# Macaron layer with a delta-rule recurrence: GpSimd's share of the recurrence moved to ScalarE and VectorE

## The edit

GpSimd does nothing in the recurrence. Its three copies go to ScalarE, with the mask left out of them. The mask is put on earlier, when the products K Q' leave PSUM: VectorE now evicts them (ScalarE did) and multiplies with the triangle. The addition of the running average goes to VectorE. VectorE makes Q after the third state step instead of the fourth, and ScalarE makes P after Q instead of Q after P. TensorE's output projection moves from before the third state product to the end of the iteration, and the residual and its statistics follow one iteration later.

```diff
-            def keep_first(o):
-
-                if not (isinstance(o, int) and o < 1):
-                    pool.wait_ge(sem("uw_done"), o)
-                g.tensor_copy(T1, TM[:, ds(o * 8, 8), :]).then_inc(sem("first_kept"), 1)
-                g.tensor_copy(VK1, VKA[:, ds(o * 8, 8), 0:64]).then_inc(sem("first_kept"), 1)
-
-            def keep_second(o, r):
-
-                if not (isinstance(o, int) and o < 2):
-                    pool.wait_ge(sem("chain_done"), o * 4 - 4)
-                g.tensor_tensor(KA[r], VKA[:, ds(o * 8, 8), CH:96], triu[:, :].unsqueeze(1).to_broadcast([P, 8, 64]), ALU.mult).then_inc(sem("second_kept"), 1)
-
-            def mixed(o, r):
-
-                pool.wait_ge(sem("od_ready"), o + 3)
-                if not (isinstance(o, int) and o < 2):
-                    pool.wait_ge(sem("osq_ready"), o + 1)
-                    pool.wait_ge(sem("on_ready"), o + 2)
-                g.tensor_tensor(both(om[r]), both(od[r]), EM[:, :, ds(o * P, P)], ALU.add).then_inc(sem("mixed_ready"), 1)
-
-            def iteration(i, r):
-                if runs(i, -1):
-                    keep_second(i + 1, 1 - r)
-                if runs(i, -2):
-                    keep_first(i + 2)
-                if runs(i, 1):
-                    mixed(i - 1, 1 - r)
-            pool.wait_ge(sem("tt_ready"), SG)
-            pool.wait_ge(sem("a_copied"), 4 * SG)
-            keep_first(0)
-            keep_second(0, 0)
-            keep_first(1)
-            for i in range(4):
-                iteration(i, i % 2)
-            with pool.Fori(2, NO // 2 - 1) as j:
-                iteration(j * 2, 0)
-                iteration(j * 2 + 1, 1)
-            iteration(NO - 2, 0)
-            iteration(NO - 1, 1)
-            pool.sem_inc(sem("first_kept"), 2)
-            pool.sem_inc(sem("second_kept"), 1)
-            iteration(NO, 0)
+            pool.wait_ge(sem("first_kept"), 2 * NO)
...
                 norms(i - 2, r)
-                proj_out(i - 3, 1 - r)
                 states_part(i, r, 2)
                 inputs_part(i, r, 3)
                 mq(i + 1, 1 - r)
                 states_part(i, r, 3)
                 inputs_part(i + 1, 1 - r, 0)
+                proj_out(i - 3, 1 - r)
...
                     got = chunks(ps[6 + n % 2][:, :], 64)
                     a(AG[:, 8 * n:8 * n + 8, :], got[:, :, 0:CH], ACT.Copy).then_inc(sem("g_copied"), 1)
-                    a(VKA[:, ds(s * M + 8 * n, 8), 64:96], got[:, :, CH:64], ACT.Copy).then_inc(sem("a_copied"), 1)
...
+            def keep_first(o):
+
+                if not (isinstance(o, int) and o < 1):
+                    act.wait_ge(sem("uw_done"), o)
+                a(T1, TM[:, ds(o * 8, 8), :], ACT.Copy).then_inc(sem("first_kept"), 1)
+                a(VK1, VKA[:, ds(o * 8, 8), 0:64], ACT.Copy).then_inc(sem("first_kept"), 1)
+
+            def keep_second(o, r):
+
+                if not (isinstance(o, int) and o < 2):
+                    act.wait_ge(sem("chain_done"), o * 4 - 4)
+                a(KA[r], VKA[:, ds(o * 8, 8), CH:96], ACT.Copy).then_inc(sem("second_kept"), 1)
...
             def take_p(o, r):
                 act.wait_ge(sem("mq_done"), o + 1)
+                act.wait_ge(sem("q_ready"), o + 1)
                 if not (isinstance(o, int) and o < 2):
                     act.wait_ge(sem("chain_done"), o * 4 - 4)
...
+                if runs(i, -1):
+                    keep_second(i + 1, 1 - r)
                 if not isinstance(i, int) or i < NO:
                     take_uw(i + 1, 1 - r)
-                if runs(i, 1):
-                    square(i - 1, 1 - r)
+                if runs(i, -2):
+                    keep_first(i + 2)
                 if runs(i, 2):
                     rms(i - 2, r)
                 if runs(i, -1):
                     take_p(i + 1, 1 - r)
+                if runs(i, 1):
+                    square(i - 1, 1 - r)
...
+            act.wait_ge(sem("tt_ready"), SG)
+            act.wait_ge(sem("a_copied"), 4 * SG)
+            act.wait_ge(sem("v_scaled"), SG)
+            keep_first(0)
+            keep_second(0, 0)
             take_uw(0, 0)
+            keep_first(1)
             take_p(0, 0)
...
+            def masked_products(s):
+
+                for n in range(M // 8):
+                    dve.wait_ge(sem("g_copied"), 4 * s + n + 1)
+                    v.tensor_tensor(VKA[:, ds(s * M + 8 * n, 8), 64:96], chunks(ps[6 + n % 2][:, :], 64)[:, :, CH:64],
+                                    triu[:, CH:].unsqueeze(1).to_broadcast([P, 8, CH]), ALU.mult).then_inc(sem("a_copied"), 1)
+
             def solve(s):
                 span_br2 = br2[:, ds(s * M, M)]
-                dve.wait_ge(sem("g_copied"), 4 * s + 4)
+                masked_products(s)
...
             def take_q(o, r):
                 dve.wait_ge(sem("mq_done"), o + 1)
-                dve.wait_ge(sem("p_ready"), o + 1)
                 v.tensor_tensor(PQs[r][:, :, CH:64], QN[:, ds(o * 8, 8), :], chunks(ps[1][:, :], 64)[:, :, CH:64],
                                 ALU.subtract).then_inc(sem("q_ready"), 1)
...
+            def mixed(o, r):
+
+                dve.wait_ge(sem("od_ready"), o + 3)
+                if not (isinstance(o, int) and o < 2):
+                    dve.wait_ge(sem("osq_ready"), o + 1)
+                    dve.wait_ge(sem("on_ready"), o + 2)
+                v.tensor_tensor(both(om[r]), both(od[r]), EM[:, :, ds(o * P, P)], ALU.add).then_inc(sem("mixed_ready"), 1)
...
                     if k == 0 and runs(i, 1):
                         gated_output(i - 1, 1 - r)
-                    if k == 2 and runs(i, 3):
-                        residual(i - 3)
+                        mixed(i - 1, 1 - r)
+                    if k == 1 and runs(i, 4):
+                        residual(i - 4)
                     if k == 2 and runs(i, 2):
                         scaled(i - 2, r)
-                if runs(i, -1):
-                    take_q(i + 1, 1 - r)
-                if runs(i, 3):
-                    next_stats(i - 3)
+                    if k == 2 and runs(i, -1):
+                        take_q(i + 1, 1 - r)
+                    if k == 3 and runs(i, 4):
+                        next_stats(i - 4)
```

More of the change, by code:

```diff
@@ L501, in _ @@
             ffn_consts(1)
-            TM = TT[:, 0:NO * 8 * CH].rearrange("p (m d) -> p m d", d=CH)
-            def keep_first(o):
-                if not (isinstance(o, int) and o < 1):
-                    pool.wait_ge(sem("uw_done"), o)
-                g.tensor_copy(T1, TM[:, ds(o * 8, 8), :]).then_inc(sem("first_kept"), 1)
-                g.tensor_copy(VK1, VKA[:, ds(o * 8, 8), 0:64]).then_inc(sem("first_kept"), 1)
-            def keep_second(o, r):
-                if not (isinstance(o, int) and o < 2):
-                    pool.wait_ge(sem("chain_done"), o * 4 - 4)
-                g.tensor_tensor(KA[r], VKA[:, ds(o * 8, 8), CH:96], triu[:, :].unsqueeze(1).to_broadcast([P, 8, 64]), ALU.mult).then_inc(sem("second_kept"), 1)
-            def mixed(o, r):
-                pool.wait_ge(sem("od_ready"), o + 3)
-                if not (isinstance(o, int) and o < 2):
-                    pool.wait_ge(sem("osq_ready"), o + 1)
-                    pool.wait_ge(sem("on_ready"), o + 2)
-                g.tensor_tensor(both(om[r]), both(od[r]), EM[:, :, ds(o * P, P)], ALU.add).then_inc(sem("mixed_ready"), 1)
-            def iteration(i, r):
-                if runs(i, -1):
-                    keep_second(i + 1, 1 - r)
-                if runs(i, -2):
-                    keep_first(i + 2)
-                if runs(i, 1):
-                    mixed(i - 1, 1 - r)
-            pool.wait_ge(sem("tt_ready"), SG)
-            pool.wait_ge(sem("a_copied"), 4 * SG)
-            keep_first(0)
-            keep_second(0, 0)
-            keep_first(1)
-            for i in range(4):
-                iteration(i, i % 2)
-            with pool.Fori(2, NO // 2 - 1) as j:
-                iteration(j * 2, 0)
-                iteration(j * 2 + 1, 1)
-            iteration(NO - 2, 0)
-            iteration(NO - 1, 1)
-            pool.sem_inc(sem("first_kept"), 2)
-            pool.sem_inc(sem("second_kept"), 1)
-            iteration(NO, 0)
+            pool.wait_ge(sem("first_kept"), 2 * NO)
             ffn_moves(1)
@@ L967, in _ @@
             take_join(SG - 1)
+            TM = TT[:, 0:NO * 8 * CH].rearrange("p (m d) -> p m d", d=CH)
+            def keep_first(o):
[7 more added lines that the diff above has]
+                a(KA[r], VKA[:, ds(o * 8, 8), CH:96], ACT.Copy).then_inc(sem("second_kept"), 1)
             def take_uw(o, r):
@@ L1011, in _ @@
                 iteration(j * 2 + 1, 1)
-            for i in range(NO - 2, NO + 2):
+            iteration(NO - 2, 0)
+            act.sem_inc(sem("first_kept"), 2)
+            act.sem_inc(sem("second_kept"), 1)
+            for i in range(NO - 1, NO + 2):
                 iteration(i, i % 2)
@@ L1415, in _ @@
                 iteration(j * 2 + 1, 1)
```

(2 more changed lines are left out.)

## The computation

```python
kbc, vc = k * beta, v * beta                       # chunks of 32
attn = solve(strict_lower(-kbc @ kc.T)) + eye      # per chunk
u, w = attn @ vc, attn @ kbc
def step(S, q_i, k_i, u_i, w_i):
    a = incl_lower(q_i @ k_i.T)
    u_new = u_i - w_i @ S
    o_i = q_i @ S + a @ u_new
    return S + k_i.T @ u_new, o_i
o = (1 - mix) * o_d + mix * ema(v, gamma)
o = o * rsqrt(mean(o * o, -1) + EPS_RMS) * onorm_w
return o @ Wo.T
```

## Baseline

| | |
|---|---|
| median of 3 runs | 624.26 us (621.08 to 626.98) |
| profiled execution | 621.09 us, span 619.3 us, granted TensorE clock 0.815 |
| busy over the span | PE 57%, DVE 50%, POOL 37%, ACT 24% |
| from 400 to 450 us (recurrence) | PE 36.68, DVE 35.63, POOL 19.38, ACT 12.31 us busy of 50; clock 0.97 |
| from 250 to 300 us (spans) | PE 43.68, DVE 26.62, POOL 12.75, ACT 16.93 us busy of 50; clock 0.83 |

### Its profile

How to read it: one execution, slowest core, us unless ns; L and a number is a source line. 1 busy time by engine, 2 the same in 40 slices (tenths; PEclk the granted TensorE clock), 3 DMA queues, 4 the chain that set the end, 5 groups by cost and what they waited for, 6 DMA issues and landing times. The chain is left out here.

```text
span 619.3 us, 19408 instructions
## 1 busy us (share of the span) xinstructions
PE 353.5 (57%) x8130; PEld 251.6 (41%) x8130; DVE 310.3 (50%) x925; ACT 149.9 (24%) x263; POOL 229.5 (37%) x277
## 2 busy tenths in 40 slices
PE   0752046506979779789751677777777572017700
PEld 0751034303444354454441456666666471005400
DVE  6696001119569547448458125777676668001105
ACT  1222012202982432422420012222222320003200
POOL 4037717740103241141240523344341007745760
PEclk9999997756999869859985598999899555558855
DMA  9811123232021140040040400000000001131319
GB/s 228 267 35 56 51 86 93 92 115 53 1 74 38 30 120 1 28 121 2 24 124 1 106 4 2 2 0 0 0 0 0 19 0 52 51 102 61 111 51 271
DMA packets 46853, 38.28 MB, mean 62 GB/s; under 512 B 13084, under 2 KB 38192, under 8 KB 46800
## 3 DMA queue, kind: packets, MB, share of 16 engines
q1 hardware_dynamic: 42704, 29.09, 17.1%
q0 software_dynamic: 4096, 8.43, 4.1%
HBM read 22.42 MB, written 15.07 MB: 61 GB/s over the span
## 5 line engine op out<-in xcount | busy, mean ns | idle before, releaser
L652 PE MATMUL bank<-XNT,cw 128*128 (+1 forms) x192 | 85.8, 603 | 3.8 <-issue 3.1
L437 POOL DMA_INDIRECT expert_rows<-XG,VKA x64 | 62.0, 969 | 66.5 <-DVE XG L1169 51.6
L444 POOL DMA_INDIRECT token_rows<-W x64 | 61.3, 958 | 42.5 <-DVE W L1196 23.9
L613 PE MATMUL bank<-ident,W 128*128 128x128 f32 x64 | 13.3, 345 | 79.3 <-DMA W<-expert_rows 79.3
L652 PEld LDWEIGHTS bank<-XNT,cw 128*128 128x128 f32 x192 | 36.3, 193 | 49.8 <-issue 48.7
L574 PE MATMUL bank<-ident,VKA 128*128 128x128 f32 x96 | 23.1, 391 | 50.2 <-DVE VKA L1227 22.6
L613 PEld LDWEIGHTS bank<-ident,W 128*128 128x128 f32 x64 | 9.4, 176 | 92.5 <-DMA W<-expert_rows 63.8
L775 PE MATMUL bank<-W 32*32 32x64 f32 x1024 | 28.1, 221 | 30.0 <-DVE W L1359 30.0
L574 PEld LDWEIGHTS bank<-ident,VKA 128*128 128x128 f32 x96 | 17.5, 214 | 55.3 <-DVE VKA L1227 24.9
L1351 DVE STREAM_TRANSPOSE W<-bank 128x64 f32<-128x64 f32 x64 | 16.0, 250 | 38.2 <-PE bank L775 37.7
L1196 DVE TENSOR_TENSOR W<-bank,VKA 128x512 f32<-128x512 f32 x8 | 5.5, 691 | 58.6 <-PE bank L626 58.6
(11 more groups left out here) (207 smaller groups left out, 811.1 us busy)
## 6 DMA issues: line engine op xcount, KB each, us to landing
W<-expert_rows SPq DMA_DIRECT2D x16, 258.0 KB, 2.8
XG<-token_rows SPq DMA_DIRECT2D x16, 256.0 KB, 4.8
W<-gate_rows SPq DMA_DIRECT2D x32, 128.0 KB, 2.9
MX<-gate_rows SPq DMA_DIRECT2D x64, 64.0 KB, 2.2
expert_rows<-XG SPq DMA_DIRECT2D x8, 258.0 KB, 7.2
X<-in_L_attn_hidden_states SPq DMA_DIRECT2D x4, 512.0 KB, 5.8
token_rows<-W SPq DMA_DIRECT2D x8, 256.0 KB, 5.9
out_x<-X SPq DMA_DIRECT2D x8, 256.0 KB, 3.8
```

The costliest lines, as they stand in the source:

```text
L437: g.indirect_dma_start(slots_d, bass.IndirectOffsetOnAxis(ap=sidx[:, n:n + 1], axis=0), XG[:, n, :], None).then_inc(s["scattered"], 16)
L444: g.indirect_dma_start(back_d, bass.IndirectOffsetOnAxis(ap=XE[e % 4][:, c, D:DI].bitcast(U32), axis=0), EO[e % 4][:, c, :], None).then_in ...
L613: last = tr(ps[e % 2][:, P * c:P * c + P], XE[e % 4][:, c, 0:D], ident[:, :])
L652: last = mm(ps[n % 4][:, :], cw[:, kind * KT + j, :], XNT[:, b, ds(s * 512 + j, 512)], start=j == 0, stop=j == KT - 1)
```

## Timing with the edit

Faster: a run takes 2.9% less time than it did.

The changed kernel takes 607.33 us (median of four runs, 605.81 to 608.12), the kernel before 625.62 us in the same comparison (621.08 to 629.39). The ratio is 0.971, with a 95% interval of 0.964 to 0.978. The time is 2 us from the predicted 605 us and inside its range.

The account below looks back on a forecast made before the run. The prediction took the recurrence to be bound by VectorE's state addition whenever GpSimd works beside it. From 624.3 us it took off 24 us (1.5 x 16) and added 5 us for the gram stage: 605 us, range 598 to 612 us.

Parts of the forecast that it names:

- GpSimd beside the state addition: Recurrence: VectorE's state addition, 0.22 us alone, takes 0.66 us beside GpSimd's copies and 1.23 us beside its mask product.
- With GpSimd idle these 1.45 us go: Recurrence, each iteration: state additions lengthened beside GpSimd put 1.01 and 0.44 us on the chain; idle GpSimd removes both.
- The order: Recurrence: Q made before the fourth state step holds the transpose up some 0.2 us instead of adding 0.4; projection moved, unpriced.
- Q's hold on the transpose: Recurrence, fourth state step: Q, now made earlier on VectorE, can hold the transpose up by some 0.2 us.
- The iteration: Recurrence, sixteen iterations: each falls from 7.03 to 5.5 us, 24 us gained in all.
- the sum on VectorE: Recurrence: GpSimd's running-average addition, about 0.42 us on VectorE, delays the second transpose by some 0.2 us.
- ScalarE's load: Recurrence: grows to about 3.4 us an iteration, no limit; the opposite case was over 7 us and about 632 us.
- The stage before: Gram stage before the recurrence: VectorE evicts only after its norm, so the solve starts 1.5 us later; four spans, 5 us.

## Looking back

### Why the prediction was right, and where its steps missed

**The main cause.** The kernel got 18.3 us faster because the recurrence got 24.5 us shorter (114.8 to 90.3 us from first to last state addition in the profiles); the stage before it takes some of that back. Some 1.5 us of the 24.5 us come with a stretch at a granted clock of 0.81 in the one profile of the kernel before. Two things together shorten it: VectorE's state addition no longer runs beside GpSimd, and two pieces of work left the chain. With only the order changed, the recurrence took 102.2 us; with only GpSimd's work moved, 98.4 us. Neither is the whole: 12.6 and 16.4 us alone, 24.5 us together. On top of the other change, GpSimd's work moved is worth 11.9 us and the order 8.1 us.

**GpSimd beside the state addition: right.** The prediction took 1.23 and 0.66 us additions for 0.22 us ones held up by GpSimd. After the change all 64 take 0.22 to 0.23 us. A GpSimd product whose result nobody uses, put back into the changed kernel, made one addition in four 0.94 us long and the recurrence 7.7 us longer. Each long addition ends some 0.08 us after GpSimd's instruction does. By the rows it depends on the operands, though no run changed those of one operation. The addition has both inputs in SBUF. The transpose from PSUM (0.24 us) and the residual, with one input in PSUM (0.41 us), ran at their usual length beside GpSimd. This agrees with the Trainium skill, "SBUF — State Buffer", section "Who interferes with whom": a VectorE instruction with two inputs in SBUF contends with a GpSimd instruction that reads SBUF, and one with at most one such input doesn't, outside VectorE's two-port modes. One input in SBUF is thus no safe sign by itself: in the stage before the recurrence VectorE's addition of a constant to 128x32 numbers took 1.14 us in three spans, beside a GpSimd product of 2.35 us, and 0.18 us in the span where GpSimd was idle.

**"With GpSimd idle these 1.45 us go": wrong as a step.** The prediction put 1.01 and 0.44 us of the long additions on the chain and took both off. With only the moves made, an iteration went from 7.03 to 6.13 us, 0.90 us; with the order changed first, the moves took off 0.87 us more (6.40 to 5.53 us). The 0.44 us of the second addition were worth nothing alone: the output projection on TensorE (0.61 us) held the next state product to the same start, and the step from product to product stayed 1.66 us. With the projection gone too it fell to 1.45 or 1.23 us in turn.

**The order: undersized.** The prediction counted the order as the 0.41 us of Q less 0.2 us, and gave the projection no figure. Alone it took 0.63 us off an iteration (7.03 to 6.40 us), 0.51 us of it in the fourth step. The 0.2 us for Q's hold on the transpose weren't paid there: the state addition behind it ended with GpSimd's product all the same, and was 1.01 us long instead of 1.23 us.

**The iteration: right in sum, in part by luck.** 5.5 us were predicted, and 5.64 and 5.43 us in turn measured. The moves were counted at 1.45 us, less 0.2 us for the sum on VectorE, and brought about 0.9 us; the order was counted at some 0.2 us and brought about 0.6 us. The two errors nearly cancel. The sum on VectorE held up the second transpose by 0.3 us in every other iteration (0.2 us in each was predicted). What the prediction didn't see is that P, now made after Q, comes last before the next iteration's first product, which waits 0.22 us for it. ScalarE's load was no limit, as predicted: it was busy 36.45 us of 70, some 2.9 us an iteration.

**The stage before: right in kind, rough in size.** The prediction gave 5 us for VectorE's eviction, by 1.5 us in each of four spans (which makes 6 us). Comparing timed kernels with and without it, less what their recurrences differ, gives estimates of 4.3 and 6.8 us. In the third span, the one that the prediction read, VectorE took 3.16 us from the norm's end to the solve, and now takes 5.62 us: 2.5 us more and not 1.5 us. TensorE waited in the first span 6.48 us (3.62 before), and 2.2 to 3.0 us between the gram's halves in the others, until VectorE came to the eviction behind its norm. With two evictions ahead of the norm these waits went from 14.2 to 5.6 us in all, but the time (604.41 us) can't be told from the changed kernel's 607.33 us: in three spans the norm's first operation now ran beside a GpSimd product and took 2.3 us instead of 0.2 us.

### What to carry to other kernels

In this kernel a small VectorE operation with two SBUF inputs cost as much as the GpSimd instruction beside it had left to run: look for one line whose longest instance is five times its median, and see what GpSimd does then. Before pricing a wait that goes away, look for the second wait that ends at nearly the same time; gains of parallel waits came only together here (0.32 us, against 0.00 and 0.08 us alone), and those of waits in a row one by one, less the wait that ended last once both were gone. When an eviction moves to another engine, find its place in that engine's order: the producer's banks stay taken through everything ahead of it. And when an operation moves to another time, see what GpSimd does then: the early evictions pushed the norm beside a GpSimd product.

### What was not expected of the hardware

The same instructions in the stage before the recurrence took 188.8 us in one profile and 193.1 us in another, with 128 gram records at 1.99 or 3.63 us after the same wait of 3.62 us and a granted clock of 0.88 against 0.81 from 175 to 230 us. Three profiles of kernels that share the changed kernel's instructions in this stage took 196.9, 199.5 and 202.8 us. Part of that is chance meeting of engines: in the longest one a 0.19 us VectorE operation started 0.16 us after a GpSimd product and took 2.23 us. A difference of 4 us between two single profiles of this kernel is no evidence about a change; the timed runs and several profiles are.
